# First layer: adjacency rows loaded as 96 and 14, value blocks of nine columns per head, another order of all engines

### What does this kernel compute?

```python
v [2, 512, 128], q [2, 128], adj [2, 512, 512, 11] int32, NONGT = 20, H = 16, dh = 8
self_feat = concat(v, q) @ W_self.T + b_self
output = self_feat
for d in range(2):
    A = adj_f if d == 0 else swapaxes(adj_f, 1, 2)
    A = A[:, :, :20, :]
    cond, vb = A.sum(-1), A @ w_bias + b_bias               # labels: mask and bias
    kv = self_feat[:, :20]
    qh = (self_feat @ Wq[d].T + bq[d]).reshape(B, N, H, dh)
    kh = (kv @ Wk[d].T + bk[d]).reshape(B, 20, H, dh)
    aff = einsum('bnhd,bmhd->bnhm', qh, kh) / sqrt(dh)
    aff = where(cond[:, :, None, :] > 0, aff, NEG) + vb[:, :, None, :]
    w = softmax(aff, axis=-1)
    out_t = einsum('bnhm,bmf->bnhf', w, kv)
    output += einsum('bnhf,hgf->bnhg', out_t, Wout[d]) + bout[d]
x = v + relu(output)
...
# layer 2: windowed attention and MLP under a modulation; layer 3: state space and MLP; layer 4: attention and gated MLP
```

### Which lines change?

The adjacency of each half is loaded as 96 rows and 14 rows, and the two step tables come with the first weights. Both adjacency casts of the first half go to ScalarE, after the four query evacuations. The labels and masks of the first half are done by direction, with VectorE's order mask, bias, maximum, mask, bias, maximum. The values are computed once for both directions, as one [120, 256] product; one product with a mask that is the sum of the three chunk masks makes both value blocks, with nine columns per head (eight values and a one), and each output matmul writes only the columns of its six (or four) heads, 54 or 36, without accumulation. Banks and the order of the instructions on TensorE, ScalarE, GpSimd and VectorE change with it, and the modulation from the time input is read later.

```diff
-VC = D + H0
 E0 = D // H0
+E0S = E0 + 1
+VC = H0 * E0S
...
-W0 = dict(wq=2 * P, wk=2 * P, kmask0=H0, bq0=2, bk0=2, lmask0=2 * M0, wbias0=1, bbias0=1, wo=2 * P, vmask0=NC0 * H0,
-          ident=P, steps_hi=T // 16, steps_lo=16, sa=1, sb=1, signc=1, dcol=1, halfpi=1, going=NT)
-W0_FIRST = 4 * P + H0 + 4 + 2 * M0 + 2
+W0 = dict(wq=2 * P, wk=2 * P, kmask0=H0, bq0=2, bk0=2, lmask0=2 * M0, wbias0=1, bbias0=1, steps_hi=T // 16, steps_lo=16,
+          wo=2 * P, vmask0=NC0 * H0, ident=P, sa=1, sb=1, signc=1, dcol=1, halfpi=1, going=NT)
+W0_FIRST = 4 * P + H0 + 4 + 2 * M0 + 2 + T // 16 + 16
+LR_WHOLE = LR - LR % 16
...
-        kvrep = sb("kvrep", [P, NC0 * HC, M0])
-        vblk = [sb(f"vblk{d}", [RC, NC0, VC]) for d in range(2)]
+        kvrep = sb("kvrep", [P, HC, M0])
+        vblk, vmask = sb("vblk", [RC, 2, H0, E0S]), sb("vmask", [RC, 2, H0])
...
-        LABEL_BANK, VALUE_BANK = (5, 6), (4, 7)
-        MOD_BANK = (6, 3)
-        OUT0 = (3, 0)
-        TURN0 = (2, 1, 2, 1)
+        VALUE_BANK = 4
+        MOD_BANK = (7, 2, 3)
+        OUT0 = (0, 1)
+        TURN0 = (2, 3, 2, 3)
...
-                                   ("adj0", adj_dst[:, :, half(0)], adj_src[:, :, half(0)]),
+                                   ("adj0", adj_dst[0:LR_WHOLE, :, half(0)], adj_src[0:LR_WHOLE, :, half(0)]),
+                                   ("adj0", adj_dst[LR_WHOLE:LR, :, half(0)], adj_src[LR_WHOLE:LR, :, half(0)]),
                                    ("w0b", tiles["w0"][:, W0_FIRST:], w0[:, W0_FIRST:]),
-                                   ("adj1", adj_dst[:, :, half(1)], adj_src[:, :, half(1)]),
+                                   ("adj1", adj_dst[0:LR_WHOLE, :, half(1)], adj_src[0:LR_WHOLE, :, half(1)]),
+                                   ("adj1", adj_dst[LR_WHOLE:LR, :, half(1)], adj_src[LR_WHOLE:LR, :, half(1)]),
...
-            def l0_values(d):
+            def l0_values():
 
                 eng.wait_ge(sem("kvrep"), 1)
-                claim(eng, VALUE_BANK[d], "vraw", d + 1)
+                claim(eng, VALUE_BANK, "vraw", 1)
                 eng.wait_ge(sem("ld_w0b"), 16)
-                for c in range(NC0):
-                    last = mm(bank(VALUE_BANK[d])[0:RC, c * P:(c + 1) * P],
-                              kvrep[:, HC * c:HC * c + HC, :].rearrange("p h m -> p (h m)"), W("wo")[:, tile_cols(d)])
-                last.then_inc(sem("vf_mm"), 1)
+                mm(bank(VALUE_BANK)[0:RC, 0:2 * P], kvrep[:, :, :].rearrange("p h m -> p (h m)"), W("wo")).then_inc(sem("vf_mm"), 1)
...
-            def l0_out(b):
+            def l0_out(b, d):
 
                 for t in range(NB):
-                    claim(eng, 2 * OUT0[b] + t, "y0", NB * (b + 1))
-                for d in range(2):
-                    eng.wait_ge(sem("w0T"), 2 * (2 * b + d) + 2)
-                    eng.wait_ge(sem("vblk"), 2 + d + 1)
-                    for t in range(NB):
-                        for c in range(NC0):
-                            n = RC if c < 2 else RLAST
-                            last = mm(PP[OUT0[b]][:, t, d * VC:(d + 1) * VC], w0T[2 * b + d][0:n, c, tile_cols(t)],
-                                      vblk[d][0:n, c, :], c == 0, c == NC0 - 1)
-                last.then_inc(sem("o0_mm"), 1)
-
-            def l0_labels(b):
-
-                claim(eng, LABEL_BANK[b], "mtb", b + 1)
+                    if d == 0:
+                        claim(eng, 2 * OUT0[b] + t, "y0", NB * (b + 1))
+                eng.wait_ge(sem("w0T"), 2 * (2 * b + d) + 2)
+                eng.wait_ge(sem("vblk"), 2)
+                for t in range(NB):
+                    for c in range(NC0):
+                        n = RC if c < 2 else RLAST
+                        hs = slice(HC * c, min(HC * (c + 1), H0))
+                        last = mm(PP[OUT0[b]][:, t, d * VC + E0S * hs.start:d * VC + E0S * hs.stop], w0T[2 * b + d][0:n, c, tile_cols(t)],
+                                  vblk[0:n, d, hs, :].rearrange("r h x -> r (h x)"))
+                if d:
+                    last.then_inc(sem("o0_mm"), 1)
+
+            def l0_labels(b, ds, k):
+
+                claim(eng, k, "mtb", b + ds[-1] + 1)
                 eng.wait_ge(sem("wlab"), 2)
-                for d in range(2):
-                    eng.wait_ge(sem(f"adj{b}_f{d}"), 1)
+                for j, d in enumerate(ds):
+                    eng.wait_ge(sem(f"adj{b}_f"), d + 1)
                     for t in range(NB):
                         for c in range(2):
-                            last = mm(bank(LABEL_BANK[b])[:, (2 * t + d) * 2 * M0:(2 * t + d + 1) * 2 * M0],
+                            at = (len(ds) * t + j) * 2 * M0
+                            last = mm(bank(k)[:, at:at + 2 * M0],
                                       adj_f[:, d, c, tile_cols(b * NB + t)], wlab[:, c, :, :].rearrange("r k m -> r (k m)"),
                                       c == 0, c == 1)
...
-            l0_labels(0)
+            l0_labels(0, (0,), 5)
+            l0_labels(0, (1,), 6)
             l0_scores(1)
-            l0_values(0)
-            l0_values(1)
-            l0_labels(1)
+            l0_values()
+            l0_labels(1, (0, 1), 5)
             l0_scores(2)
             l0_scores(3)
             l0_turn(0)
             l0_turn(1)
+            l0_out(0, 0)
             modulations(0)
-            modulations(1)
             l0_turn(2)
-            l0_out(0)
+            l0_out(0, 1)
+            l0_turn(3)
+            l0_out(1, 0)
             l0_self()
-            l0_turn(3)
-            l0_out(1)
+            l0_out(1, 1)
...
+            modulations(1)
...
-                if b == 0:
-                    eng.wait_ge(sem("ld_adj0"), 16)
-                    act.copy(adj_f[:, 0, :, half(0)], adj[:, 0, :, half(0)]).then_inc(sem("adj0_f0"), 1)
+            eng.wait_ge(sem("ld_adj0"), 32)
+            for d in range(2):
+                act.copy(adj_f[:, d, :, half(0)], adj[:, d, :, half(0)]).then_inc(sem("adj0_f"), 1)
             eng.wait_ge(sem("bsum"), 1)
             for b in range(G):
                 eng.wait_ge(sem("sfT"), b + 1)
                 ident_act(sfbT[:, half(b)], sfT[:, xhalf(b)], bsum[:, 0:1]).then_inc(sem("sfbT"), 1)
-            eng.wait_ge(sem("ld_adj1"), 16)
+            eng.wait_ge(sem("ld_adj1"), 32)
             for d in range(2):
-                act.copy(adj_f[:, d, :, half(1)], adj[:, d, :, half(1)]).then_inc(sem(f"adj1_f{d}"), 1)
+                act.copy(adj_f[:, d, :, half(1)], adj[:, d, :, half(1)]).then_inc(sem("adj1_f"), 1)
...
-            for d in range(2):
-                eng.wait_ge(sem("vf_mm"), d + 1)
-                act.copy(vraw[d], bank(VALUE_BANK[d])[0:RC, 0:NC0 * P]).then_inc(sem("vraw"), 1)
+            eng.wait_ge(sem("vf_mm"), 1)
+            act.copy(vraw.rearrange("r d h e -> r (d h e)"), bank(VALUE_BANK)[0:RC, 0:2 * P]).then_inc(sem("vraw"), 1)
             l0_exp(0)
             l0_exp(1)
             l0_evac(0)
+            l0_evac(1)
             l0_exp(2)
-            l0_evac(1)
             l0_exp(3)
...
-            pool.tensor_copy(kvrep[:, :, :], sfT[:, 0:M0].unsqueeze(1).to_broadcast([P, NC0 * HC, M0]))\
+            pool.tensor_copy(kvrep[:, :, :], sfT[:, 0:M0].unsqueeze(1).to_broadcast([P, HC, M0]))\
                 .then_inc(sem("kvrep"), 1)
-            eng.wait_ge(sem("ld_w0b"), 16)
...
-            tt(tA[:, :], tA[:, :], tB[:, :], ALU.subtract).then_inc(sem("angles"), 1)
-            for d in range(2):
-
-                pool.tensor_copy(vblk[d][:, :, D:VC], W("vmask0")[0:RC, :].rearrange("r (c h) -> r c h", c=NC0))\
-                    .then_inc(sem("vblk"), 1)
-
             def l0_sub(g):
                 eng.wait_ge(sem("mx0"), g + 1)
                 v = w0p[:, g, :, :].rearrange("p t (h m) -> p (t h) m", m=M0)
                 tt(v, v, mx0[:, g, :].unsqueeze(2).to_broadcast([P, NB * H0, M0]), ALU.subtract).then_inc(sem("sub0"), 1)
 
+            eng.wait_ge(sem("ld_w0b"), 16)
+            vm = W("vmask0")[0:RC, :].rearrange("r (c h) -> r c h", c=NC0)
+            tt(vmask[:, 0, :], vm[:, 0, :], vm[:, 1, :], ALU.add).then_inc(sem("vmask"), 1)
+            l0_sub(0)
+            eng.wait_ge(sem("vmask"), 1)
+            tt(vmask[:, 1, :], vmask[:, 0, :], vm[:, 2, :], ALU.add).then_inc(sem("vmask"), 1)
+            tt(tA[:, :], tA[:, :], tB[:, :], ALU.subtract).then_inc(sem("angles"), 1)
+            l0_sub(1)
+            eng.wait_ge(sem("vmask"), 2)
+            pool.tensor_copy(vblk[:, :, :, E0], vmask[:, 1, :].unsqueeze(1).to_broadcast([RC, 2, H0])).then_inc(sem("vblk"), 1)
+            eng.wait_ge(sem("vraw"), 1)
+            tt(vblk[:, :, :, 0:E0], vraw, vmask[:, 1, :].unsqueeze(1).unsqueeze(3).to_broadcast([RC, 2, H0, E0]), ALU.mult)\
+                .then_inc(sem("vblk"), 1)
             pool.tensor_copy(bc_cond[:, :], W("cond").to_broadcast([P, P])).then_inc(sem("bcast"), 1)
             eng.wait_ge(sem("silu_c"), 1)
             pool.tensor_copy(bc_silu[:, :], silu_c[:, :].to_broadcast([P, P])).then_inc(sem("bcast"), 1)
```

(65 more changed lines are left out.)

### What does the profiler show before the change?

The page is one execution under the profiler, slowest core; times in us unless marked ns, Lnnn a source line. Parts: engine busy times, 40 slices in busy tenths (PEclk is TensorE's granted clock), DMA queues, the critical chain, the costliest instruction groups (busy, mean ns, idle before and its releaser), DMA issues.

```text
span 138.8 us, 2762 instructions; the slowest of 8 cores (133.5 to 138.8 us)
## 1 busy us (share of the span) xinstructions
PE 125.6 (91%) x1040; PEld 89.7 (65%) x1040; DVE 85.8 (62%) x260; ACT 56.0 (40%) x117; POOL 37.6 (27%) x77
## 2 busy tenths in 40 slices
PE   7699996999999999989999997999999889676893
PEld 2488985997666786647788484479664456554372
DVE  0079879977868870346787679653594983821322
ACT  4108416829482362711481300192145055158140
POOL 1113899832239920002622100340400000000110
PEclk9999999999999985577799999999999999999999
DMA  3899998500000000000000000000000000000000
GB/s 71 247 246 273 337 327 304 193 5 0 0 7 2 0 5 0 0 0 5 0 0 0 2 5 0 0 0 0 0 0 5 0 0 5 0 5 0 0 0 19
DMA packets 2498, 7.15 MB, mean 52 GB/s; under 512 B 198, under 2 KB 1462, under 8 KB 2230
## 3 DMA queue, kind: packets, MB, share of 16 engines
q1 hardware_dynamic: 2342, 6.72, 15.8%
q10 hardware_dynamic: 144, 0.27, 0.6%
HBM read 6.92 MB, written 0.07 MB: 50 GB/s over the span
## 4 chain that ended last, share of the span: by engine, by line
PE 74%; DVE 11%; ACT 5%; issue 4%; DMA 3%; POOL 1%; ACTq 0%; DVEq 0%
PE pp L314 66%; ACT window L947 4%; DVE early L1143 3%; DMA xT<-xt 3%; PE pp L469 3%; DVE nm L1560 3%; PE pp L599 2%; DVE early L1507 2%; PE pp L374 1%; ACT hT L799 1%; DVE xn L1149 1%; DVE mx L1272 1%; ACT early L824 1%; PE pp L685 1%; PE pp L745 1%
## 5 line engine op out<-in xcount | busy, mean ns | idle before, releaser
L966 POOL TENSOR_TENSOR rstd<-var,mhalf 128x2 f32<-128x2 f32 (+1 forms) x11 | 7.5, 683 | 75.6 <-DVE var L1149 75.6
L314 PE MATMUL pp<-zeros 128*128 128x512 bf16 x89 | 26.0, 422 | 1.0 <-POOL zeros L968 1.0
L799 ACT ACTIVATE hT<-pp,shf,scl 128x256 f32<-128x256 f32 (+1 forms) x11 | 6.1, 553 | 26.9 <-PE pp L469 26.8
L314 PEld LDWEIGHTS pp<-zeros 128*128 128x128 bf16 x89 | 9.1, 107 | 9.4 <-issue 3.4
L947 ACT ACTIVATE window<-pp 128x512 f32<-128x512 f32 x16 | 8.3, 603 | 8.0 <-PE pp L314 8.0
L1560 DVE TENSOR_REDUCE nm<-pp 128x1 f32<-128x512 f32 x16 | 10.1, 684 | 2.1 <-PE pp L314 2.1
L314 PE MATMUL pp<-hT,w_sb 128*128 128x256 f32 (+1 forms) x48 | 10.1, 355 | 0.0
L314 PEld LDWEIGHTS pp<-hT,w_sb 128*128 128x128 f32 x48 | 7.8, 197 | 2.3 <-ACT hT L799 1.7
L1143 DVE TENSOR_TENSOR X<-pp,Xb 128x256 f32<-128x256 f32 (+1 forms) x8 | 3.1, 391 | 8.6 <-PE pp L314 8.6
L873 ACT ACTIVATE gT<-pp,w_sb 128x256 f32<-128x256 f32 x16 | 7.1, 474 | 2.1 <-PE pp L314 2.0
L314 PEld LDWEIGHTS pp<-wff2g,gT 128*128 128x128 f32 x64 | 7.5, 192 | 0.1
(11 more groups left out here) (238 smaller groups left out, 262.6 us busy)
## 6 DMA issues: line engine op xcount, KB each, us to landing
wm_sb<-wm SPq DMA_DIRECT2D x1, 1290.0 KB, 14.1
w_sb<-w SPq DMA_DIRECT2D x1, 1068.5 KB, 18.4
early<-adj SPq DMA_DIRECT2D x2, 440.0 KB
rw_sb<-rows SPq DMA_DIRECT2D x1, 832.0 KB, 15.5
w_sb<-w SPq DMA_DIRECT2D x1, 798.5 KB, 16.9
w_sb<-w SPq DMA_DIRECT2D x1, 706.0 KB, 19.3
w_sb<-w SPq DMA_DIRECT2D x1, 287.0 KB, 4.9
xT<-xt ACTq DMA_DIRECT2D x1, 266.0 KB, 4.5
```

The costliest lines, as they stand in the source:

```text
L314: return pe.matmul(o, l, r, start=start, stop=stop)
L799: return act.activation(o, i, ACT.Identity, bias=bias, scale=scale)
L966: return pool.tensor_tensor(o, a, b, op)
```

### How fast was the old version?

| what | value |
|---|---|
| time, median of 3 runs | 142.52 us (140.07 to 143.05) |
| the profiled execution's own time | 140.6 us |
| its span, slowest core (core 3) | 138.8 us |
| spans of the eight cores | 137.5, 137.8, 136.8, 138.8, 133.5, 138.4, 136.4, 136.2 us |
| mean granted TensorE clock, same order | 0.975, 0.963, 0.973, 0.951, 1.0, 0.951, 0.962, 0.95 |
| busy: TensorE, VectorE, ScalarE, GpSimd | 125.6, 85.8, 56.0, 37.6 us |

### What was predicted before the run?

First layer bound by a relay of VectorE, GpSimd, ScalarE and TensorE; 1.4 us gained less 0.1 for a small add, 142.5 to 141.2 us, stated as 140.9 because earlier times scatter mostly downward; range 138.4 to 143.0.

### Did it help?

The edit cost 1.5% of the run time.

The changed kernel took 142.82 us (median of 4, 142.05 to 143.3), the kernel before 141.31 us beside it (140.07 to 143.05). The ratio is 1.015, 95% interval 1.008 to 1.022: slower by about 2.1 us (1.5 us between the two medians), where 1.3 us less was forecast.

A forecast was written before the change was run, and what follows sets the result against it.

The forecast's parts named there:

- saves about a tenth: First layer, TensorE: equally many output matmuls, 144 columns becoming at most 54, save about a tenth of 3.12 us.
- turn 3: First layer, TensorE: transposes of the last group's weights, forecast to reach 27.9 us.
- the third and fourth half outputs: First layer, TensorE: the third forecast to reach 29.3 us, the last to end near 31.3.
- the transposes of the self features: First layer, TensorE: these transposes, taking 0.60 us, forecast to reach 29.9 us.
- the final sum of the first half: First layer: waits for the self transposes, so forecast at 29.9 us instead of 30.69, a gain of 0.8 us.
- late casts and a late transfer: Strongest slower way: query evacuations ahead of ScalarE's casts and a late 14-row transfer slip all engines 3 us; slower overall 0.06.
- third bias add: First layer, VectorE: forecast to start about 1 us sooner, at 19.0 us.
- turn 2: First layer, TensorE: transposes of the third group, forecast at 24.8 to 25.6 us.
- first subtraction: First layer, GpSimd: no longer waits for the whole angle computation and small copies; forecast near 17.6 us instead of 19.75.
- The values: First layer, TensorE: twelve value matmuls of 1.48 us become two, about 0.3 us.
- Time gained there should reach the end: Everything behind the first layer follows from its output, so its gain, 1.3 us in all, should reach the kernel's end.

### Why was the prediction wrong?

**The main cause.** The forecast was 1.3 us less, from values made once, earlier labels and outputs moved into TensorE's idle time. But TensorE fell from its full clock (2.4 GHz) to half (1.2 GHz) in the first layer on all eight cores, at 21.8 to 26.7 us, for some 14 us of that stage on seven of them and 17 on one; before, two of eight lost it there, for some 3 and 7 us. The first layer became 3.7 us longer on the median core (36.1 instead of 32.4 us); from there to the end it took 0.7 us less, where the time at half clock shrank from 8.6 to 3.7 us, and the whole kernel, by its slowest core, took 1.5% longer. What brought it was the narrowing of the output matmuls from 144 to 54 and 36 columns, 48 instructions as before, in a stretch that also has idle spots. Widened back to 144 columns in the changed kernel, they gave a ratio of 0.997 (0.992 to 1.002) instead of 1.015 (1.008 to 1.022), and no fall before 31.9 us. Narrowed alone in the kernel before, they took it to 147.9 us beside 140.9 (the lowest to 145.5 beside 140.0), at a mean clock of 0.930 beside 0.964. The share of busy time hides this: TensorE is counted busy for 5.00 of 5.00 us in stretches at either level, with weight loads for 4.83 us of it at half the clock and 5.00 at the full one.

**The failed step.** The prediction took from the narrower output matmuls only a gain: 144 columns becoming at most 54 "saves about a tenth". At the full clock it does, and a little more: a half output took 1.43 us, and 1.64 with 144 columns in the same order. But it priced every later step (turn 3, which transposes the weights of the last of four groups, the third and fourth half outputs, and the transposes of the self features) by durations at the full clock, and never asked whether the clock would stay with less work per instruction. Turn 3 took 1.51 us instead of 0.85, a half output 2.62 instead of 1.43, and the final sum of the first half waited for the transposes of the self features until 31.9 us, not 29.9. The fall itself was named neither in the sum nor among the ways to the other side; those spoke of late casts and a late transfer, and neither came: the first bias add started 9.2 us after the first matmul on xT, instead of 9.8. (The 145.6 us given for that way is 0.1 us more than 142.5 and 3.) That 142.8 us lies inside the forecast range of 138.4 to 143.0 is luck: the range was laid around a time of 142.5 us for the kernel before, which took 141.3 beside the changed one.

**The wait that was overlooked.** Turn 3 claims a bank that VectorE reads for the modulation, now behind the end of the angles: up to 0.86 us of idle TensorE. With the read put first, five of eight cores lost the clock only at 30.6 to 33.5 us, for 3 to 7 us of the stage, two not at all, and the kernel took 141.8 us beside 142.0 of the one before (the lowest 141.6 beside 140.2). With the wait kept and three 512-column matmuls on zeros in it, the clock fell early on three of eight cores, and the median core spent 3.5 us of the stage at half clock instead of 13.8; one core still spent 17, and the time was 142.8 us. But on three of eight cores of the changed kernel the clock fell 0.6 us or more before the wait began, and on three within 0.1 us of its start, so its idle time cannot be what brought those falls. With the wait lengthened elsewhere, 2.28 us of idle time ahead of the first turn, it took 151.4 us. So both count, the narrow matmuls and what stands around them, and how they do together is not shown. In the kernel before, with its wide matmuls, four 512-column matmuls on zeros in the idle spot changed nothing that was measured (140.8 beside 142.0 us, the lowest of both 140.2).

**What was right.** The third bias add came at 18.9 us (19.0), turn 2 (the transposes of the third group) at 24.0 (24.8). The first subtraction came at 16.1, earlier than the 17.6 forecast. The values took 0.59 us instead of 1.48, where 0.3 was forecast. With 144 columns, so with the clock held, the first layer took 31.1 us instead of 32.4. That these are just the 1.3 us of the forecast is in part luck: the forecast counted on the narrow matmuls, and the single cores lie between 29.8 and 31.6 us, those of the kernel before between 30.4 and 35.9.

**Why even that gain did not reach the end.** "Time gained there should reach the end" was the second wrong step. In the second layer, from VectorE's first product for the rotation of the positions (rope) to its first maximum, it took 7.86 us instead of 6.56, so 1.3 us were given back. VectorE's second rope sum now started 0.07 us behind a GpSimd product and took 1.75 us instead of 0.80; held back behind that sum, in the changed kernel with 144 columns, GpSimd left it at 0.69, and the distance fell to 6.79. Its time, 139.7 us at a ratio of 0.994 (0.986 to 1.002), is too uncertain to confirm the gain. The Trainium skill, "SBUF — State Buffer", section "Who interferes with whom", says that a VectorE instruction with two SBUF inputs contends with a GpSimd instruction that reads SBUF, and that issue order decides who blocks. The trace agrees: where VectorE's sum came first, it was GpSimd's product that took 1.72 us, and 1.27 where GpSimd came first. The remaining 0.23 us may belong to the modulation from the time input, which VectorE now reads in that stretch (0.15 us); that was not tried by itself.

**How the clock behaved.** In the traces the clock fell 0.2 us behind an idle spot of 2.8 us in the kernel before, and at 23.5 us in the one narrowed alone, amid turns and matmuls of one column. Without the wait at turn 3 it fell at 30.8 us on core 0, in a stretch counted as fully busy. The Trainium skill, "TensorE: Matmul & The Clock Gate", section "What's actually happening", says that "the default state is throttled, and activity releases the throttle". Its return in the kernel before, by 29 us on core 1 under outputs of 144 columns, agrees with it, if activity isn't what the page of the profile counts as busy.

**Open.** Each half clock before 70 us was shared out differently from core to core: after an early fall the later one, near 48 to 60 us, was often shorter (3.7 us instead of 8.6 in the medians). Why was not tried. Nor is it settled why in the kernel before, narrowed alone, the clock fell on two cores ahead of any narrow matmul. The adjacency split, the labels by direction and the single mask product were not tried by themselves.

### What carries over to other kernels?

Before making TensorE's matmuls narrower at the same number of instructions, look at the granted clock of the stretch and what stands around it: where weight loads bound the time, the columns save little, and here they cost the clock. Price a stretch with idle spots at both levels of the clock, and put the one at half clock among the rivals. When one stage is made shorter, look at which instructions of other engines will now start together behind it.

### What did the runs show of the hardware?

- A core's busy share of TensorE says nothing of its clock: 5.00 of 5.00 us busy at 1.00 and at 0.50.
- The same half output, 12 matmuls, took 1.43 us at 54 and 36 columns, about 1.64 at 144, and 2.62 at 54 and 36 with half the clock: the width is worth 0.2 us, the clock 1.2.
- An idle spot of 2.28 us, with narrow output matmuls behind it, was followed by half-clock stretches on seven of eight cores, 14 to 24 us of them in the first layer. In the kernel before, one of 0.8 to 1.6 us on seven cores was followed by one on a single core, of some 3 us, and one of 2.8 us on the eighth core by one of some 7 us.
- A 128x512 VectorE sum of two SBUF tiles took 0.69 to 0.80 us alone or ahead of GpSimd, and 1.75 started 0.07 us behind it; GpSimd's product took 1.27 us in front and 1.72 behind.
